# Reordered instructions in the head, the first pass and the feed-forward entry of a graph attention layer

### What is the reference?

```python
hs = layer_norm(x, ln1_scale, ln1_bias)          # 4096 x 512, sources
ht = layer_norm(h_target, ln1_scale, ln1_bias)   # targets
q = (ht @ Wq + bq).reshape(T, H, HD) / sqrt(HD)  # 8 heads of 64
k = (hs @ Wk + bk).reshape(S, H, HD)
v = (hs @ Wv + bv).reshape(S, H, HD)
logits = where(adj != 0, einsum('thd,shd->hts', q, k), -1e30)
ctx = einsum('hts,shd->thd', softmax(logits), v).reshape(T, D)
ht = layer_norm(ht + ctx @ Wo + bo, ln2_scale, ln2_bias)
ht = ht + gelu(ht @ W1) @ W2
return _layernorm(x + ht)
```

### What was edited?

In the head, VectorE takes the statistics of three target tiles before it waits for the spread scale and bias rows (`pad_ok`), finishes tile 0, and then does the fourth tile's statistics and the other three tiles; the low part of Wq's second half comes after all four `TQ` instead of between them, and the first `Q` waits for each half of Wq's low part by itself. ScalarE casts Wk's two halves around the first `Q` copy, ahead of the second one. In the first period, the copies of the first two V tiles move from unit 0 to unit 1, and the shift of the next pair of heads is found in the last unit of the pair before, ahead of that unit's sum. At the end, ScalarE casts the first context tile before the first feed-forward weight.

```diff
 def done_tasks(u):
-        at = u if u % 2 == 0 and u not in apart else u - 1 if u - 1 in apart else None
+        late = [0] + apart
+        at = u if u % 2 == 0 and u not in late else u - 1 if u - 1 in late else None
 def scalar(act):
         x_hi(0, 0)
         x_hi(0, 1)
+        weights_hi("K", 0)
         take(("Q", 0))
+        weights_hi("K", 1)
         x_hi(0, 2)
         x_hi(0, 3)
         scale_of_x(0)
         first_cols_hi()
         take(("Q", 1))
-        weights_hi("K", 0)
-        weights_hi("K", 1)
         first_rank_rows()
         take(("Q", 2))
...
         copy_acc(PAIRS - 1)
+        context(0)
         split(0)
-        context(0)
         context(1)
 def vector(dve):
-        for q in range(QT):
+        for q in range(QT - 1):
             moments(0, q)
-            if q == 0:
-                dve.wait_ge(pad_ok, 1)
+        dve.wait_ge(pad_ok, 1)
+        less_mean(0, 0, scale1)
+        times_rstd(0, 0, bias1)
+        moments(0, QT - 1)
+        for q in range(1, QT):
             less_mean(0, q, scale1)
-            if q > 0:
-                times_rstd(0, q - 1, bias1)
-        times_rstd(0, QT - 1, bias1)
+            times_rstd(0, q, bias1)
         for q in range(QT):
             take(("TQ", q))
-            if q == 1:
-                weights_lo(dve, "Q", 1)
+        weights_lo(dve, "Q", 1)
...
         for u, (p, m, j) in enumerate(units):
-            if (p, j) == (0, 0):
+            if u == 0:
                 first_shift(u)
...
-            if not grouped(u):
+            found = p == 0 and j == QT - 1 and u + 1 < UNITS
+            if not grouped(u) and not found:
                 add_probs(u)
             for task in done_tasks(u):
                 if task in rank:
                     take(task)
+            if found:
+                first_shift(u + 1)
+                add_probs(u)
 def tensor(pe):  # in project(task)
-            wait_operands(task)
+            if task != ("Q", 0):
+                wait_operands(task)
             for k in range(KT):
+                if task == ("Q", 0) and k % 2 == 0:
+                    wait_taken(pe, ("TQ", QT - 1))
+                    by, count = w_lo_by["Q", k // 2]
+                    pe.wait_ge(w_lo_ok[by], count)
```

### What does the profiler show before the change?

One profiled execution on the slowest core, in us unless ns is written; L12 is line 12 of the kernel. 1 busy time (PEld: TensorE's weight loads), 2 busy tenths in 40 slices (PEclk: granted clock), 3 DMA queues, 4 the chain that ended last, 5 costly groups with the idle time before them and its releaser, 6 DMA issues.

```text
span 576.5 us, 9268 instructions; the slowest of 8 cores (574.7 to 576.5 us)
## 1 busy us (share of the span) xinstructions
PE 546.1 (95%) x3513; PEld 358.5 (62%) x3513; DVE 461.8 (80%) x551; ACT 317.0 (55%) x393; POOL 71.4 (12%) x61
## 2 busy tenths in 40 slices
PE   4798989999999999999999999999999988999995
PEld 1666746666666665666666566666544467888883
DVE  5876788689999988998998899888989785456436
ACT  1575445566655656565565656556579636244340
POOL 2430001001001000100100010000000015353432
PEclk9998999999999999999999999999999989999998
DMA  7943153333132331321333111310054016200002
GB/s 224 287 130 92 2 136 105 39 99 104 5 93 74 58 94 36 93 40 56 77 53 93 39 38 3 110 37 2 1 149 144 9 65 209 85 2 0 2 2 77
DMA packets 35793, 42.70 MB, mean 74 GB/s; under 512 B 17348, under 2 KB 17348, under 8 KB 35740
## 3 DMA queue, kind: packets, MB, share of 16 engines
q1 hardware_dynamic: 35740, 42.02, 27.3%
HBM read 40.73 MB, written 1.11 MB: 73 GB/s over the span
## 4 chain that ended last, share of the span: by engine, by line
PE 82%; DVE 9%; issue 4%; ACT 4%; DMA 0%; POOLq 0%; SPq 0%; POOL 0%; ACTq 0%; DVEq 0%
PE f_w_ps L2341 27%; PE f_acc_ps L2434 17%; PE f_s_ps L2422 13%; PE f_acc_ps L2556 7%; PE f_acc_ps L2566 4%; PE f_w_ps L2330 3%; PE f_s_ps L2566 3%; DVE f_prob_late L2053 1%; PE f_acc_ps L2484 1%; DVE f_prob L2053 1%; PE f_w_ps L2321 1%; PE f_w_ps L2422 1%; PE f_acc_ps L2389 1%; ACT f_prob L1876 1%; DVE f_x_stats L1968 1%
## 5 line engine op out<-in xcount | busy, mean ns | idle before, releaser
L2341 PE MATMUL f_w_ps<-f_wkv,f_zt 64*128 64x512 f32 x768 | 191.5, 393 | 0.0
L2341 PE MATMUL f_w_ps<-f_zt,f_wkv 64*128 64x512 f32 x720 | 185.6, 393 | 2.3
L2341 PEld LDWEIGHTS f_w_ps<-f_zt,f_wkv 64*128 64x128 f32 x720 | 131.5, 186 | 26.3 <-PE f_w_ps L2341 12.3
L2341 PEld LDWEIGHTS f_w_ps<-f_wkv,f_zt 64*128 64x128 f32 x768 | 135.9, 185 | 15.6
L2422 PE MATMUL f_s_ps<-f_q,f_kst 64*128 64x512 f32 x726 | 108.3, 402 | 3.7 <-ACT f_prob_late L1876 1.9
L1876 ACT ACTIVATE f_prob_late<-f_s_ps,f_top,f_x_scale 128x1024 f32<-128x1024 f32 x60 | 72.4, 1207 | 69.6 <-PE f_s_ps L2422 51.8
L1876 ACT ACTIVATE f_prob<-f_s_ps,f_top,f_x_scale 128x1024 f32<-128x1024 f32 x61 | 73.7, 1207 | 65.2 <-PE f_s_ps L2422 55.8
L2422 PEld LDWEIGHTS f_s_ps<-f_q,f_kst 64*128 64x128 f32 x726 | 65.4, 185 | 47.8 <-issue 23.5
L2053 DVE TENSOR_TENSOR f_prob<-f_prob,f_edge 128x1024 f32<-128x1024 f32 x60 | 73.1, 1218 | 17.4 <-ACT f_prob L1876 17.1
L2053 DVE TENSOR_TENSOR f_prob_late<-f_prob_late,f_edge 128x1024 f32<-128x1024 f32 x60 | 73.2, 1220 | 13.1 <-ACT f_prob_late L1876 13.0
L2072 DVE TENSOR_TENSOR f_sums<-f_sums,f_prob 128x1024 f32<-128x1024 f32 x60 | 73.4, 1223 | 2.6 <-ACT f_prob L1876 0.7
(11 more groups left out here) (151 smaller groups left out, 583.0 us busy)
## 6 DMA issues: line engine op xcount, KB each, us to landing
f_xt<-in_xt SPq DMA_DIRECT2D x32, 256.0 KB, 4.6
f_adj<-in_adj_t SPq DMA_DIRECT2D x16, 512.0 KB, 4.4
f_w_raw<-in_w SPq DMA_DIRECT2D x4, 2048.0 KB, 13.5
f_z<-in_x SPq DMA_DIRECT2D x28, 256.0 KB, 2.7
f_ht<-in_h_target SPq DMA_DIRECT2D x4, 256.0 KB, 5.2
f_sums<-in_Wq SPq DMA_DIRECT2D x2, 512.0 KB, 7.1
f_v<-in_x SPq DMA_DIRECT2D x1, 1024.0 KB, 10.6
f_sums<-in_Wk SPq DMA_DIRECT2D x2, 512.0 KB, 14.0
```

Of the source, the lines that this page charges most:

```text
L2341: last = pe.matmul(task_bank(task), x, y, start=((part, k, i) == (0, 0, 0)), stop=False)
```

### How long did it take before?

| | |
|---|---|
| time, median of 3 (range) | 578.58 us (577.91 to 578.84) |
| time of the profiled execution | 578.37 us |
| its span, slowest core (all cores) | 576.5 us (574.7 to 576.5) |
| PE busy | 546.1 us, 95% of the span |
| DVE, ACT, POOL busy | 461.8, 317.0, 71.4 us |
| chain that ended last, share of PE | 82% |
| granted TensorE clock, 56 to 58 us and 465 to 467 us | 0.50 of full speed in each |
| granted clock, 50 to 52 us and 461 to 463 us | 1.00 in each |

### Did it help?

Change in run time: -0.34%.

| | before | after |
|---|---|---|
| time, median of 8 runs | 578.71 us | 576.67 us |
| ratio after to before, 95% interval | | 0.9966 (0.9955 to 0.9976) |
| profiled execution, its time and slowest core's span | 578.37, 576.5 us (core 1) | 576.25, 574.4 us (core 5) |
| spans of the eight cores | 574.7 to 576.5 us | 571.9 to 574.4 us |

So the kernel became faster by 0.34%, 2.0 us, where 5.8 us had been forecast, and 576.67 us lies above the range of 570.2 to 575.8 us.

A forecast was written before the change was run, and what follows sets the result against it. TensorE was taken to bound the kernel (95% busy), so only its waits could be won: 0.9 + 1.4 + 0.7 + 1.6 + 1.2 = 5.8 us, taking 578.6 to 572.8 us, range 570.2 to 575.8.

The forecast's parts named there:

- the wait at unit 8: First period, third turn of a maximum: TensorE's 1.41 us wait goes, counted as 1.4 us.
- Casting the first context tile before the feed-forward weight: End of attention: VectorE's 2.26 us subtraction runs without GpSimd's beside it, so the output projection starts 1.6 us earlier.
- The other three terms of the sum: 0.9 us in the head, 0.7 us for the clock at unit 0, 1.2 us for the clock in the projection.
- The head: Before the first scores: statistics in VectorE's idle time and a later Wq subtraction start queries earlier; 0.9 us kept.
- the earlier start: Head, first query product: queries start some 2.2 us earlier.
- The hold-up: Head: Wk's casts delay the first query copy, the source casts and the turn of the statistics; 1.3 us off the gain.
- The swap of the first V copies: Unit 0: worth nothing itself, but the granted clock, 0.50 after this gap, may stay up; 0.7 us counted.
- a clock that would stay up in the projection: End: with the 1.76 us gap closed, the 4.24 us product shrinks towards 2.95 us; 1.2 us counted.
- The forecast way to a slower kernel: Head: late Wk stalls ScalarE, the third query waits, TensorE idles into half clock; 580.5 us, slower by over 0.2% given 0.04.

### Why the prediction missed by 3.8 us

The main cause of the measured 2.0 us is two waits of TensorE that the change removes, less what it gives back. Finding the next pair's shift ahead of a sum took the wait at unit 8 away: 16.24 us became 14.76 us on all eight cores, and with that part alone put into the kernel before it was 14.76 us on all eight as well. Casting the first context tile before the feed-forward weight brought the output projection 1.56 us nearer to the denominators, 9.25 to 7.69 us, also by itself. Both were forecast, at 1.4 and 1.6 us. The other three terms of the sum failed.

- The head was to give 0.9 us: queries that start 2.2 us earlier, less 1.3 us for Wk's early casts, which hold up the source casts and so the turn of the source statistics. The first scores came no earlier (mean 44.29 us before, 44.39 us after).
  - The step that failed is the earlier start, which was 1.4 us on the mean of the cores and 0.8 us from the slowest core before to the slowest after. It goes with the landing of the second target, for which VectorE now waits (2.44 us on the slowest core): the queries start at 17.3 to 17.9 us on the four cores where that target's statistics begin by 5.8 us, and at 18.6 to 19.1 us on the four where they begin at 6.9 to 7.3 us.
  - The hold-up was sized about right, at some 1.2 us on the mean. Five cores idle 0.9 to 1.1 us on TensorE before the turn, and some wait for the third query's bank too, together 0.9 us on the mean of eight; the way from the turn to the first scores takes 14.62 us in place of 14.33 us. Before, and with Wk's casts put back behind the second query copy, no core waits there and the way takes 14.33 us. On that way lies GpSimd's 2.4 us subtraction, which the early casts move onto VectorE's first source subtraction, 1.73 us in place of 0.74 us; the sum didn't have it, and its part in the hold-up isn't separated.
  - On the slowest core TensorE doesn't wait between the first query product and the turn. There the start's 0.8 us went to the pace of the products, one per 0.43 us for 6.0 us, in place of 4.1 us before, until it rose to one per 0.23 us: some 0.9 us, which the sum didn't have either. How long the slow pace lasts differs by core, 2.9 to 6.2 us in the changed kernel, so this part is taken as chance.
  - With Wk's casts put back, the first scores came at 42.7 us, 1.66 us earlier, of which about 0.4 us is pace.
- The swap of the first V copies was to be worth nothing by itself, and 0.7 us were counted because the clock might stay up. But the swap cost time: the next projection on TensorE waits 0.61 us for the moved copies, and with them put back the stretch between the first two turns of a maximum was 0.5 us shorter at either clock (19.05 for 19.57 us, 20.6 for 21.1 us). The clock did stay up, but on three of eight cores, and the time is that of the slowest core, which fell. With the copies put back it stayed up on five, so the swap isn't what holds it.
- At the end 1.2 us were counted for a clock that would stay up in the projection. That loss was read on one core: before, core 1 took 15.32 us from the projection to the first feed-forward product, the other seven 14.09 to 14.11 us at full clock. So only that core had it to win. (The full-clock product was read as 2.95 us; the next of its kind took 3.02 us.) After, all eight took 14.74 to 14.76 us: GpSimd's subtraction, now later, met VectorE's subtraction of the second context tile (1.88 us), and 0.65 us went back, which the sum didn't have. With the swap of the two casts alone put into the kernel before it was 14.74 to 14.76 us as well. From core 1 before to core 5 after 0.57 us remained of the term, and on core 5 another 0.66 us was lost behind it, where the granted clock was 0.84 between 489 and 495 us.

Forecast less measured on the slowest cores: 1.2 us in the head, 1.1 us at unit 0, 0.6 us in the projection and 0.7 us behind it, 3.6 of the 3.8 us.

The forecast way to a slower kernel, a late Wk that stalls ScalarE ahead of the first query copy, happened in kind: ScalarE stood 1.7 to 4.8 us for Wk, and on five of eight cores the copy came straight behind Wk's cast. On the mean the hold-up and the pace ate the head's gain, and the gains elsewhere outlived it.

The Trainium skill, in "SBUF — State Buffer", section "Who interferes with whom", says that a VectorE instruction with two SBUF inputs contends with a GpSimd instruction that reads SBUF; its section "Summary: rules for kernel authors" says that the second of the two to issue waits until the first is done. The traces agree: in three such meetings (1.73, 1.88 and, with the feed-forward weight's cast moved behind the second context tile's, 1.18 us) VectorE's instruction ended 0.54 to 0.55 us after GpSimd's did, whatever it had waited. In the last of these runs VectorE's addition at 463.96 us, which reads PSUM and runs wholly beside GpSimd's subtraction, took its usual 0.69 us.

What stays open is which cores fall to half clock near 56 us. Before it was eight of eight in the profiled execution, after five, with Wk's casts put back one, with the V copies put back three, with both put back seven. The changed kernel and the one with the weight cast moved, which have the same head, fell on 47 of 57 and on 11 of 38 cores, counted over several executions, so no rule was found.

### What carries over to other kernels?

Read a term on all cores before it enters the sum: a wait that all eight show is removed on all eight, a dip of the clock on one is worth what the next slowest core leaves of it. When an engine's work is moved earlier, price what it waits for there, and follow the helper that it triggers: a subtraction on GpSimd that moves with a cast collides wherever VectorE reads two SBUF operands at that time. Work moved into an idle stretch gains only from the moment its operands land, so read the landing on every core.

### What did the runs show of the hardware that was not expected?

The same instructions on eight cores differ by under 0.2 us in the stages that no clock or DMA disturbs (second to third turn 14.76 to 14.77 us, 349.8 to 350.0 us for the long middle), so a stage read on all cores settles differences that the times can't. One fall to half clock (0.50 granted, 1.2 GHz) in the first period costs about 1.6 us (19.05 against 20.6 us). On two cores of the changed kernel the granted clock also fell to 0.81 for some 5 us in the feed-forward part, which cost 0.7 us there.
